# The same instructions in another order on four engines: a four-layer graph network

### Which function is being tuned?

```python
x = _layernorm(x + _L0_gnn_ref(x, adj, ...))  # masked softmax of leaky_relu(q_i + k_j), 8 heads; then fp_w, sigmoid
x = _layernorm(x + _L1_gnn_ref(x, adj, ...))  # h = (1 + eps) x + adj @ x; relu(h @ W1 + b1) @ W2 + b2
x = _layernorm(x + _L2_gnn_ref(x, adj, ...))  # h = (eps x + adj @ x) @ W1 + b1; silu(rmsnorm(h)) @ W2 + b2
x = _layernorm(x + _L3_gnn_ref(x, adj, ...))  # masked softmax of leaky_relu(e_i + e_j), 4 heads
```

### What does the change do?

No instruction is added, taken away or resized. The lists of TensorE, ScalarE, VectorE and GpSimd are put into another order, and with TensorE's list the banks that its steps get. The list of the stores is unchanged. `head_sum`, `gate`, `norm/T` and the like are steps of the layers; `/T`, `/C`, `/D` and `/F` are the norms behind layers 0 to 3.

```diff
@@ -55,52 +55,52 @@
     tensor="""
-        0:fold_qk 0:fold_qk3 0:rows0 0:fold_values/0 0:offsets0 0:fold_values/1 0:values/1 0:turn_K0 0:values/0
...
-        0:hidden1 2:values/3 2:spread0/2 3:values/3 0:project1 3:spread0/3 2:attend/0 3:spread0/1 3:spread0/0
...
-        0:project2 3:aggregate1 2:aggregate2 1:turn_silu/1 3:hidden1 1:turn_silu/0 2:hidden2/0 3:project1 0:turn_x3
-        2:hidden2/1 1:project2 3:aggregate2 0:rows3 0:values3 3:hidden2/1 3:hidden2/0 0:offsets3 1:turn_x3
-        2:turn_silu/0 0:turn_K3 1:rows3 2:turn_silu/1 2:project2 1:offsets3 0:spread3/1 3:turn_silu/0 3:turn_silu/1
-        1:values3 0:spread3/0 1:turn_K3 3:project2 2:turn_x3 1:spread3/1 2:rows3 0:attend3 3:turn_x3 2:offsets3
-        1:spread3/0 3:rows3 0:turn_out3 2:turn_K3 3:offsets3 2:spread3/1 2:spread3/0 1:attend3 3:turn_K3 2:values3
-        3:spread3/0 1:turn_out3 2:attend3 3:spread3/1 3:values3 2:turn_out3 3:attend3""",
+        0:fold_qk 0:fold_qk3 0:rows0 0:fold_values/0 0:offsets0 0:fold_values/1 0:turn_K0 0:values/0 0:values/1
...
+        0:hidden1 2:values/0 3:values/3 0:project1 3:spread0/0 2:attend/1 2:attend/0 3:spread0/3 3:spread0/1
...
+        3:aggregate1 2:aggregate2 3:hidden1 1:turn_silu/1 2:hidden2/0 3:project1 1:turn_silu/0 2:hidden2/1 1:project2
+        0:turn_x3 3:aggregate2 0:rows3 0:values3 3:hidden2/1 3:hidden2/0 0:offsets3 1:turn_x3 2:turn_silu/0 0:turn_K3
+        1:rows3 2:turn_silu/1 2:project2 0:spread3/1 1:offsets3 3:turn_silu/0 3:turn_silu/1 1:values3 0:spread3/0
+        3:project2 1:spread3/1 2:turn_x3 1:turn_K3 2:rows3 0:attend3 3:turn_x3 2:offsets3 1:spread3/0 2:values3
+        3:rows3 2:turn_K3 2:spread3/1 3:offsets3 0:turn_out3 2:spread3/0 3:turn_K3 1:attend3 3:spread3/0 1:turn_out3
+        2:attend3 3:spread3/1 3:values3 2:turn_out3 3:attend3""",
     scalar="""
-        0:value_weights/0 0:exponentials0 0:value_weights/1 0:values/1 0:factors0 0:values/0 0:edges0/0 0:edges0/1
...
-        3:sum1 2:sum2 3:relu1 2:squares/0 1:silu_T/1 0:x3_T 1:silu_T/0 2:squares/1 3:sum2 2:tanh2/0 2:tanh2/1
-        3:squares/1 0:values3 3:squares/0 1:x3_T 0:exponentials3 2:silu_T/0 2:silu_T/1 3:tanh2/0 3:tanh2/1 0:factors3
-        0:edges3/1 3:silu_T/0 1:factors3 3:silu_T/1 1:exponentials3 0:edges3/0 2:x3_T 1:values3 1:edges3/1 3:norm/D
-        3:x3_T 0:out3_T 2:exponentials3 1:edges3/0 2:factors3 2:edges3/1 3:exponentials3 2:edges3/0 1:out3_T 2:values3
-        3:factors3 3:edges3/0 2:out3_T 3:values3 3:edges3/1""",
+        0:value_weights/0 0:exponentials0 0:factors0 0:value_weights/1 0:values/0 0:values/1 0:edges0/0 0:edges0/1
...
+        3:sum1 2:sum2 3:relu1 1:tanh2/0 1:silu_T/1 2:squares/0 1:silu_T/0 2:squares/1 0:x3_T 3:sum2 2:tanh2/0
+        2:tanh2/1 3:squares/1 3:squares/0 1:x3_T 0:values3 2:silu_T/0 0:exponentials3 2:silu_T/1 3:tanh2/0 0:factors3
+        3:tanh2/1 0:edges3/1 3:silu_T/0 3:silu_T/1 1:exponentials3 1:values3 0:edges3/0 2:x3_T 1:factors3 1:edges3/1
+        3:norm/D 3:x3_T 0:out3_T 2:exponentials3 1:edges3/0 2:factors3 2:values3 2:edges3/1 3:exponentials3 2:edges3/0
+        1:out3_T 3:factors3 3:edges3/0 2:out3_T 3:values3 3:edges3/1""",
     vector="""
-        0:qk_weights 0:bias_terms/0 0:kmax0 0:bias_terms/1 0:qk3_weights 0:logits0 1:limits 0:bias_terms/2
-        0:bias_terms/3 0:weights0/0 0:weights0/1 0:bias0 0:weights0/2 0:head_sum/0 0:weights0/3 0:head_sum/1
-        1:weights0/0 0:head_sum/2 1:weights0/1 0:moments/T 1:weights0/3 1:weights0/2 1:head_sum/0 1:head_sum/1
-        1:head_sum/2 2:weights0/1 2:weights0/0 2:weights0/2 0:residual1 1:residual0 0:moments/C 2:weights0/3
-        1:moments/T 0:norm/C 2:head_sum/0 2:head_sum/1 3:weights0/1 3:weights0/0 3:weights0/3 3:weights0/2
-        2:head_sum/2 1:residual1 0:gate/0 0:gate/1 2:moments/T 1:moments/C 3:head_sum/0 1:norm/C 3:head_sum/1
-        3:head_sum/2 0:silu/0 0:silu/1 3:moments/T 2:residual1 2:moments/C 1:gate/1 3:norm/T 1:gate/0 2:norm/C
-        1:silu/1 0:residual2 1:silu/0 0:moments/D 0:norm/D 3:residual1 3:moments/C 3:norm/C 1:residual2 2:gate/0
-        1:moments/D 2:gate/1 0:kmax3 2:silu/0 1:norm/D 0:logits3 2:silu/1 1:kmax3 3:gate/0 3:gate/1 3:silu/0
-        2:residual2 3:silu/1 1:logits3 2:moments/D 0:weights3/1 2:norm/D 1:split3 3:residual2 3:moments/D 0:weights3/0
-        2:kmax3 1:weights3/1 2:logits3 3:kmax3 0:normalise3 1:weights3/0 3:logits3 2:weights3/1 0:moments/F
-        2:weights3/0 0:norm/F 1:normalise3 3:weights3/0 1:moments/F 2:normalise3 3:weights3/1 2:residual3 1:norm/F
-        2:moments/F 3:normalise3 3:residual3 3:moments/F 2:norm/F 3:norm/F""",
+        0:qk_weights 0:bias_terms/0 0:kmax0 0:bias_terms/1 0:logits0 0:bias_terms/2 0:bias_terms/3 0:qk3_weights
+        0:weights0/0 0:bias0 0:weights0/1 0:weights0/2 0:head_sum/0 0:weights0/3 1:limits 0:head_sum/1 0:head_sum/2
+        1:weights0/0 1:weights0/1 1:weights0/2 0:moments/T 1:weights0/3 1:head_sum/0 1:head_sum/1 1:head_sum/2
+        2:weights0/0 1:residual0 2:weights0/1 1:moments/T 0:residual1 2:weights0/2 0:moments/C 2:head_sum/0 0:norm/C
+        2:weights0/3 2:head_sum/1 3:weights0/0 2:head_sum/2 3:weights0/2 3:weights0/1 1:residual1 0:gate/1 1:moments/C
+        2:moments/T 0:gate/0 3:weights0/3 1:norm/C 3:head_sum/0 3:head_sum/1 3:head_sum/2 0:silu/0 0:silu/1
+        3:moments/T 2:residual1 2:moments/C 1:gate/1 3:norm/T 2:norm/C 0:residual2 1:gate/0 1:silu/1 0:moments/D
+        1:silu/0 0:norm/D 3:residual1 3:moments/C 3:norm/C 1:residual2 2:gate/0 1:moments/D 2:gate/1 0:kmax3 2:silu/0
+        1:norm/D 2:silu/1 0:logits3 1:kmax3 3:gate/0 3:gate/1 3:silu/0 2:residual2 3:silu/1 2:moments/D 1:logits3
+        0:weights3/1 1:split3 2:norm/D 3:residual2 3:moments/D 0:weights3/0 2:kmax3 1:weights3/1 2:logits3 3:kmax3
+        1:weights3/0 3:logits3 0:normalise3 2:weights3/1 2:weights3/0 0:moments/F 1:normalise3 3:weights3/0 0:norm/F
+        1:moments/F 2:normalise3 3:weights3/1 2:residual3 1:norm/F 2:moments/F 3:normalise3 3:residual3 3:moments/F
+        2:norm/F 3:norm/F""",
     gpsimd="""
-        0:split0 0:limits 0:x_terms 1:x_terms 0:residual0 2:limits 0:rsqrt/T 0:own_terms 2:x_terms 0:bias_parts
-        0:rsqrt/C 3:limits 1:rsqrt/T 1:own_terms 3:x_terms 0:rms 2:own_terms 2:residual0 2:rsqrt/T 1:rsqrt/C
+        0:limits 0:split0 0:own_terms 0:x_terms 2:limits 1:own_terms 3:limits 1:x_terms 0:residual0 0:rsqrt/T
+        0:bias_parts 2:x_terms 1:rsqrt/T 0:rsqrt/C 2:own_terms 3:x_terms 0:rms 2:residual0 1:rsqrt/C 2:rsqrt/T
         3:own_terms 3:residual0 1:rms 3:rsqrt/T 2:rsqrt/C 0:rsqrt/D 3:rsqrt/C 2:rms 1:rsqrt/D 3:rms 0:split3 2:rsqrt/D
-        3:rsqrt/D 2:split3 0:residual3 3:split3 0:rsqrt/F 1:residual3 1:rsqrt/F 2:rsqrt/F 3:rsqrt/F""",
+        3:rsqrt/D 2:split3 3:split3 0:residual3 0:rsqrt/F 1:residual3 1:rsqrt/F 2:rsqrt/F 3:rsqrt/F""",
 )
```

More of the change, by code:

```diff
@@ L63 @@
-        0:hidden1 2:values/3 2:spread0/2 3:values/3 0:project1 3:spread0/3 2:attend/0 3:spread0/1 3:spread0/0
-        2:attend/1 2:attend/2 2:attend/3 0:aggregate2 3:values/2 1:aggregate1 3:spread0/2 2:attend/4 1:hidden1
-        0:hidden2/0 2:attend/5 0:hidden2/1 3:attend/0 1:project1 3:attend/3 3:attend/1 3:attend/4 3:attend/5
-        3:attend/2 1:aggregate2 2:aggregate1 1:hidden2/1 2:hidden1 1:hidden2/0 0:turn_silu/0 2:project1 0:turn_silu/1
-        0:project2 3:aggregate1 2:aggregate2 1:turn_silu/1 3:hidden1 1:turn_silu/0 2:hidden2/0 3:project1 0:turn_x3
@@ L73 @@
-    scalar="""
-        0:value_weights/0 0:exponentials0 0:value_weights/1 0:values/1 0:factors0 0:values/0 0:edges0/0 0:edges0/1
[L75 to L79, removed]
-        3:sum1 2:sum2 3:relu1 2:squares/0 1:silu_T/1 0:x3_T 1:silu_T/0 2:squares/1 3:sum2 2:tanh2/0 2:tanh2/1
-        3:squares/1 0:values3 3:squares/0 1:x3_T 0:exponentials3 2:silu_T/0 2:silu_T/1 3:tanh2/0 3:tanh2/1 0:factors3
-        0:edges3/1 3:silu_T/0 1:factors3 3:silu_T/1 1:exponentials3 0:edges3/0 2:x3_T 1:values3 1:edges3/1 3:norm/D
-        3:x3_T 0:out3_T 2:exponentials3 1:edges3/0 2:factors3 2:edges3/1 3:exponentials3 2:edges3/0 1:out3_T 2:values3
-        3:factors3 3:edges3/0 2:out3_T 3:values3 3:edges3/1""",
@@ new lines @@
+        0:fold_qk 0:fold_qk3 0:rows0 0:fold_values/0 0:offsets0 0:fold_values/1 0:turn_K0 0:values/0 0:values/1
+        0:spread0/0 0:spread0/1 0:values/2 1:values/1 0:fold_bias 0:spread0/2 0:values/3 0:attend/0 0:spread0/3
+        0:attend/1 1:values/0 1:spread0/0 0:attend/2 0:attend/3 1:spread0/1 1:values/3 1:spread0/2 0:attend/5
+        0:attend/4 2:spread0/1 2:values/2 1:spread0/3 1:values/2 2:values/3 3:values/0 1:attend/1 1:attend/0
+        2:spread0/3 1:attend/3 1:attend/2 1:attend/5 1:attend/4 0:aggregate1 2:spread0/0 2:values/1 2:spread0/2
@@ new lines @@
+        0:hidden1 2:values/0 3:values/3 0:project1 3:spread0/0 2:attend/1 2:attend/0 3:spread0/3 3:spread0/1
+        3:values/2 2:attend/3 2:attend/2 3:spread0/2 0:aggregate2 2:attend/5 1:aggregate1 2:attend/4 3:values/1
```

(12 more changed lines are left out.)

### What does the profiler show before the change?

One profiled execution on the slowest core, in us unless ns is written; L12 is line 12 of the kernel. 1 busy time (PEld: TensorE's weight loads), 2 busy tenths in 40 slices (PEclk: granted clock), 3 DMA queues, 4 the chain that ended last, 5 costly groups with the idle time before them and its releaser, 6 DMA issues.

```text
span 128.3 us, 2629 instructions; the slowest of 8 cores (126.8 to 128.3 us)
## 1 busy us (share of the span) xinstructions
PE 118.0 (92%) x798; PEld 91.0 (71%) x798; DVE 107.0 (83%) x365; ACT 87.1 (68%) x207; POOL 47.5 (37%) x88
## 2 busy tenths in 40 slices
PE   6996999999999999999999999999999899989900
PEld 2584748886699669987899779869586655656900
DVE  6612469999898999999998969656989998999981
ACT  4000599999999799978434375473779998998400
POOL 2000320700489602860275465204271144262240
PEclk9999999999999999999999999999999999999975
DMA  4889992000000000000000000000000000001012
GB/s 121 212 241 256 270 323 79 0 0 0 3 5 0 0 0 5 3 0 0 0 3 5 0 0 0 5 0 0 3 3 0 5 0 0 0 0 41 5 41 82
DMA packets 4573, 5.48 MB, mean 43 GB/s; under 512 B 336, under 2 KB 3920, under 8 KB 4560
## 3 DMA queue, kind: packets, MB, share of 16 engines
q1 hardware_dynamic: 4560, 5.32, 14.7%
HBM read 4.79 MB, written 0.52 MB: 41 GB/s over the span
## 4 chain that ended last, share of the span: by engine, by line
PE 70%; DVE 11%; DMA 7%; ACT 3%; issue 3%; SPq 2%; POOLq 1%; DVEq 0%; POOL 0%; ACTq 0%
PE bank L586 22%; PE bank L573 11%; DVE Wt L1015 7%; DMA fpw_sb<-fpw 7%; PE bank L598 6%; PE bank L632 5%; PE bank L650 4%; PE bank L555 3%; PE bank L623 3%; PE bank L607 3%; PE bank L640 2%; PE bank L678 2%; PE bank L533 2%; PE bank L497 2%; PE bank L633 1%
## 5 line engine op out<-in xcount | busy, mean ns | idle before, releaser
L788 ACT ACTIVATE Wt<-bank,minus_E,E 128x256 f32<-128x256 f32 x80 | 38.8, 627 | 0.5 <-PE bank L555 0.3
L1015 DVE SCALAR_TENSOR_TENSOR Wt<-Wt,E,limit 128x256 f32<-128x256 f32 x80 | 35.8, 509 | 0.0
L586 PEld LDWEIGHTS bank<-G,Wt 128*128 128x128 f32 x256 | 29.7, 192 | 1.3 <-issue 1.1
L586 PE MATMUL bank<-G,Wt 128*128 128x129 f32 x256 | 30.4, 275 | 0.0
L573 PE MATMUL bank<-Wp,xT 128*128 128x512 f32 x32 | 15.8, 596 | 0.0
L1037 DVE SCALAR_TENSOR_TENSOR zsum<-bank,rden,zsum 128x128 f32<-128x128 f32 x56 | 15.5, 343 | 0.3
L743 ACT COPY G<-bank 128x512 f32<-128x512 f32 x16 | 9.6, 646 | 1.8 <-PE bank L573 1.8
L1209 POOL TENSOR_TENSOR row_R<-row_R 64x256 f32<-64x256 f32 x4 | 2.4, 606 | 19.0 <-ACT row_R L759 19.0
L555 PE MATMUL bank<-row_R,select 96*128 96x256 bf16 (+1 forms) x48 | 8.6, 277 | 0.1
L632 PE MATMUL bank<-late_sb,agg2T 128*128 128x512 f32 x16 | 8.2, 593 | 0.0
L731 ACT COPY Wp<-bank 128x512 f32<-128x512 f32 x2 | 1.2, 585 | 10.0 <-PE bank L497 9.9
(11 more groups left out here) (151 smaller groups left out, 236.3 us busy)
## 6 DMA issues: line engine op xcount, KB each, us to landing
adjT<-adjT SPq DMA_DIRECT2D x4, 256.0 KB, 9.7
late_sb<-late SPq DMA_DIRECT2D x1, 833.0 KB, 11.4
rows_sb<-row_pack SPq DMA_DIRECT2D x1, 704.0 KB, 10.9
xT<-xT SPq DMA_DIRECT2D x4, 128.0 KB, 5.1
fpw_sb<-fpw SPq DMA_DIRECT2D x1, 512.0 KB, 8.5
x_in<-x SPq DMA_DIRECT2D x4, 128.0 KB, 10.1
out<-x SPq DMA_DIRECT2D x4, 128.0 KB, 1.8
fold_sb<-fold SPq DMA_DIRECT2D x1, 320.0 KB, 3.4
```

Source lines behind the costliest of these rows:

```text
L586: mm = pe.matmul(out_bank[:, k:k + GV], Wt[p][:, m, h, n * P:(n + 1) * P], G[p][:, m, h, :], start=m == 0, stop=m == NB - 1)
L788: nc.scalar.activation(spread_row if in_bank(s, m) else weight_buffer[s][p][:, m, h, :], spread_row, ACT.Relu, scale=E[s][p][:, m, column: ...
L1015: nc.vector.scalar_tensor_tensor(out=w, in0=edges, scalar=E2[s][p][:, m, column:column + 1], in1=limit[g][:, m, :], op0=ALU.add, op1=ALU.m ...
```

### What were the times without the change?

| what | value |
|---|---|
| time, median of 3 runs | 130.21 us (130.19 to 130.26) |
| profiled execution, its own time | 130.28 us |
| its span, slowest core (all cores) | 128.3 us (126.8 to 128.3 us) |
| TensorE busy | 118.0 us, 92% |
| VectorE busy | 107.0 us, 83% |
| ScalarE busy | 87.1 us, 68% |
| GpSimd busy | 47.5 us, 37% |
| chain that ended last | TensorE 70%, VectorE 11%, DMA 7%, ScalarE 3%, issue 3% |

### What did the forecast say?

TensorE was taken to bound from about 16 to 90 us, then ScalarE's edges and the last weights, moments and norms. Sum: 130.21 - 0.0 (limit tile) - 0.6 (ScalarE's gaps) = 129.6 us, range 128.6 to 130.9.

### Faster or slower?

The kernel needs nearly the same time, 0.31% more.

The changed kernel takes 130.55 us against 130.26 us of the kernel before in the same series. The ratio is 1.0031 (95% interval 1.0018 to 1.0043), so it is slower by about 0.4 us by the ratio and by 0.29 us by the medians of 20 executions each. The profiled execution took 130.37 us, its slowest core spans 128.4 us. Forecast was 129.6 us, 0.6 us faster; the range, 128.6 to 130.9 us, holds the time, the direction is wrong.

The account below looks back on a forecast made before the run.

Parts of the forecast that it names:

- TensorE is busy 10.00 of 10 us in the middle: From about 16 to 90 us: a new order can't shorten the full stretch, only hold it or open stalls.
- The stalls that the prediction feared on the other side: Middle: two or three pairings no longer meet, TensorE stalls 0.3 us each, 131.0 us; slower by over 0.2%: chance 0.31.
- The wait for the limit tile: At the start: VectorE's 2.70 us idle for graph 0's limit tile should go, worth 0.0 us at the end.
- The failed step: From 90 to 100 us: earlier value copies and exponentials take 0.6 us of ScalarE's roughly 1.56 us of gaps.
- the last edges (118.04 us) and the last weights, moments and norms set the end, and their order is unchanged: At the end: the bound moves, and from ScalarE 9.49 and VectorE 9.93 of 10 us on, these steps set the end.
- Moments behind the weights: Graph 0's moments behind graph 2's weights start those about 0.6 us sooner, but ScalarE's chain of edges doesn't wait for them.

### Why was the prediction wrong?

Moments are counted here from the first product of TensorE's value fold, to the end of the last norm on VectorE, as the median of the cores of one profiled execution; by this ruler the kernel before takes 113.78 us and the changed kernel 113.99 us. "Tail" means the last passage of layer 3 in all four lists, from graph 3's last product for the logits (rows3) on.

**The main cause: the new order of layer 3's tail costs 0.46 us, and VectorE, full there, can't give it back.** The kernel took 130.55 us against 130.26 us. With the old order put back in the tail alone, the changed kernel's last norm ends at 113.53 us instead of 113.99 us, and the time ratio to the kernel before goes from 1.0031 (1.0018 to 1.0043) to 0.9981 (0.9961 to 1.0001). The new tail alone, put into the kernel before, costs 0.44 us, with a ratio of 1.0027 (1.0008 to 1.0046). Everything else in the change together gains 0.25 us.

**TensorE is busy 10.00 of 10 us in the middle, so a new order can't shorten it, only hold it: right for layer 0, wrong behind it.** The last attention product of layer 0 begins at 57.89 us before and at 57.98 us in the changed kernel. The stalls that the prediction feared on the other side, from steps that no longer meet, are no more than these 0.09 us there. But at the last aggregation of layer 2, behind the same work and still within the stretch that was called full, the changed kernel is ahead by 0.22 us (76.42 against 76.64 us). Of the 0.31 us gained between these two points, 0.28 us are one stall: the four products with which TensorE goes from graph 3's first to graph 2's second aggregation took 0.89 us, as graph 2's norm stood behind a gate tile in VectorE's list, and take 0.61 us with the norm first. A window that reads full can still hold a wait of 0.28 us.

**The wait for the limit tile is worth nothing at the end: right.** VectorE's 2.70 us of idle time for it are gone, and it idles 2.35 us for ScalarE's edges instead, as the prediction said of these edges. TensorE's first attention product begins at 8.38 us in both kernels. (The 16.33 us at which the prediction has the tile come are where GpSimd begins it; VectorE goes on at 17.05 us.)

**The failed step: the gain has to come from ScalarE's gaps between 90 and 100 us, "I take 0.6 us of it", and the sum has no term for what follows them.** ScalarE's idle time there did fall by 0.38 us (busy 8.44 of 10 us before, 8.82 now). Part of the gain is one step moved into a gap: with graph 0's factors between the two tanh tiles of graph 3, and a spread ahead of its neighbour, the kernel before ends 0.14 us sooner (113.64 instead of 113.78 us). The 0.6 us had no working behind it, and all that the change gains ahead of the tail is 0.25 us, 0.11 us of it from elsewhere. Above all the sum put the reordered tail at nothing, and this term, 0.46 us of loss, is the larger one and turns the sign.

**Where the lead is lost: one product ahead of the last rows3.** The rows of the changed kernel around the last key maximum:

```profile
105.89 0.37 ACT L743 COPY x3T<-bank 128x256 f32<-128x256 f32 x1 [0.71 <-PE bank L658]
...
106.29 0.61 PE L665 MATMUL bank<-late_sb,x3T 128*128 128x128 f32 x4
106.73 0.59 PE L533 MATMUL bank<-x3T,Wqk 128*100 128x256 f32 x2
107.37 0.43 DVE L957 TENSOR_REDUCE kmax<-bank 4x1 f32<-4x256 f32 x1 [0.72 <-PE bank L533]
```

And of the kernel before:

```profile
106.78 0.65 PE L533 MATMUL bank<-x3T,Wqk 128*100 128x256 f32 x2
...
107.47 0.43 DVE L957 TENSOR_REDUCE kmax<-bank 4x1 f32<-4x256 f32 x1 [0.45 <-PE bank L533]
```

These rows count from the start of the span. In the changed kernel x3T is turned and copied by 106.26 us (105.89 + 0.37), but line 665 (graph 2's values3) stands first in TensorE's list and takes 0.44 us (106.73 - 106.29). VectorE idles 0.72 us instead of 0.45 us for rows3 (line 533). The changed kernel was 0.25 us ahead when x3T was turned, and is not ahead at the key maximum. The value product is not needed until graph 2's attend3, behind its weights. With it put back behind graph 1's attend3, the key maximum comes 0.27 us sooner and the end 0.15 us sooner; with it moved forward in the old tail, the end comes 0.15 us later on the cores that keep their clock.

**From there "the last edges (118.04 us) and the last weights, moments and norms set the end, and their order is unchanged": half right, and it pointed at the wrong engine.** ScalarE's last edges end 0.12 us sooner in the changed kernel, VectorE's last weights 0.21 us later. From the last key maximum on, VectorE issues 56 instructions in a row with 0.9 us of idle time in all, 0.64 us of it the wait for the last reciprocal root. The windows of the kernel before showed it at 9.93 of 10 us from 110 to 120 us, above ScalarE's 9.49. On an engine that is full to the end, what delays or lengthens an instruction is paid in large part: 0.15 of 0.27 us for the value product, 0.60 of 0.69 us for a held tile (below).

**What lengthens it: GpSimd.** In both kernels two tiles behind the key maximum are long because a GpSimd operation runs beside them. Before, they take 1.28 and 0.95 us and now 0.92 and 1.42 us, where an undisturbed one takes 0.47 us. Together they hold VectorE 1.30 us before and 1.40 us now, which is 0.10 of the 0.19 us that the stretch behind the key maximum grew by. Most of the rest is one overlap fewer: a tile of graph 1's weights begins 0.03 us behind the one ahead of it, where tiles of a run otherwise begin 0.08 us ahead of the end of the one before; what holds it was not found. That the hold is real, and not a wait for edges, was shown by cutting graph 0's residual on GpSimd to one column of each node block: the 1.42 us tile fell to 0.73 us and the stretch from 18.69 to 18.09 us. The Trainium skill, page "SBUF — State Buffer", section "Who interferes with whom", states that a VectorE instruction with two SBUF inputs contends with a GpSimd instruction that reads SBUF, and one with at most one SBUF input (outside the modes that use both ports) does not. The traces agree: all the long tiles are of the form with two SBUF inputs, up to 1.42 us, and the form with one input in PSUM took 0.469 to 0.483 us throughout the changed kernel.

**Moments behind the weights free these "about 0.6 us sooner": begun sooner, ended no sooner.** Graph 2's last weights were to begin sooner with graph 0's moments out of the way. Their first two tiles begin at 100.44 us instead of 101.26 us, 0.8 us sooner, but last 1.82 us instead of 0.86 us, since they now meet GpSimd's split and residual. The weights end at about the same moment as before (103.04 against 102.91 us), with the moments still to do. What was gained in the order was lost in contention.

**What stays open.** The 0.46 us of the tail split into 0.15 us for the value product and about 0.3 us for the rest: the places of turn_out3, the spreads, the normalisation, moments and norm of graph 0. With the value product back in its old place, the two held tiles make 0.12 of these 0.31 us (held 1.41 us, against 1.29 us in the old tail); the other 0.19 us are not traced to a step. The one attempt to take a part of it singly failed: with VectorE's old list alone put back in the tail, VectorE waited 2.09 us for a turn_out3 that TensorE's new list has later, and the kernel took 134.99 us. Of the 0.25 us won ahead of the tail, 0.11 us are not pinned by a run; the stall of 0.28 us that left TensorE's aggregations is the likely source, and no run has it alone.

### What carries over to other kernels?

Before counting on gaps that a new order could fill, look for the last engine that runs full to the end, and follow what releases its first instruction there. Here a lead of 0.25 us was gone at the last key maximum because one product that nobody needed yet stood ahead of the one that VectorE waited for, and behind that point a held tile was paid almost in full (0.60 of 0.69 us). Give work that isn't urgent a place behind the operand that the full engine waits for, and keep GpSimd's SBUF operations away from VectorE's instructions with two SBUF inputs, next to those that read PSUM (a place that no run here tried). Orders of several engines are one object: VectorE's list put back alone in the tail opened a wait of 2.09 us and cost 2.3 us on the one core that kept its clock; on the other seven the granted clock fell behind these waits, and the kernel took 3.4% more than the kernel before, many times what the whole reordering moved.

### What did the runs show of the hardware that was not expected?

- A GpSimd residual of 128x256 elements holds a VectorE tile for most of its own length: 0.69 us of hold (1.42 to 0.73 us) went with a GpSimd span that fell from 0.71 to 0.37 us on the page.
- A GpSimd operation on 32 partitions holds a VectorE tile of 128 partitions too: beside GpSimd's split of 32x256 elements (0.60 us) a tile took 0.92 us instead of 0.47 us.
- A wait of 1.09 us on TensorE was followed, on some cores and not on others, by a fall of the granted clock: with the value product early in the old tail, core 4 was granted 0.66 from 115 to 120 us and ended 2.4 us behind core 2, which stood still for the same 1.09 us and kept 1.00. The kernel took 131.97 us, 1.1% more than the kernel before, where the move itself costs 0.15 us on the cores that keep their clock. With VectorE's old list alone in the tail, seven of eight cores fell to half the clock (core 0 to 0.50 from 115 to 120 us, where core 5 kept 1.00) and ended up to 2.75 us behind the eighth. The Trainium skill, page "TensorE: Matmul & The Clock Gate", section "What's actually happening", states that a hardware monitor sets the clock by how busy the engine was of late, and that the monitor's window doesn't restart when a kernel starts. That agrees with rows in which the same work on two cores is followed by 0.66 and by 1.00.
